# Second wide layer of a graph network begun inside the first one's sweeps

### What is the reference?

```python
def _gcn_conv(x, src, dst, norm, W, b, n_nodes):
    h = x @ W
    msg = h[src] * norm[:, None]
    out = jax.ops.segment_sum(msg, dst, num_segments=n_nodes)
    return out + b
...
h = jax.nn.relu(_gcn_conv(x, src, dst, norm, W1, b1, n))
h = jax.nn.relu(_gcn_conv(h, src, dst, norm, W2, b2, n))
h = _gcn_conv(h, src, dst, norm, W3, b3, n)
return h @ Wl + bl
...
# SAGE
summed = jax.ops.segment_sum(x[src], dst, num_segments=n_nodes)
h_neigh = summed / jnp.maximum(deg, 1.0)[:, None]
return x @ W_self + h_neigh @ W_neigh + b
...
x = _layernorm(x + _L0_gnn_ref(...), axis=-1)
x = _layernorm(x + _L1_gnn_ref(...), axis=-1)
x = _layernorm(x + _L2_gnn_ref(...), axis=-1)
x = _layernorm(x + _L3_gnn_ref(...), axis=-1)
```

### What was edited?

The second wide stage, ("gcn", 0), gets the scheme that the SAGE stage had. Its units are made (`dense`, `dense_unit`) during the sweeps of "start"; its first sweep now covers blocks 5 to 8, and 33 of its 49 chunks run in front of the last sweep of "start". That last sweep is loaded without the wait on the load two before. From its second sweep on "start" takes its left operand from the features in place and no longer from copies made by ScalarE. The two stages' features and sums lie in different halves of the side buffers. In ("gcn", 2), the SAGE units in front of the last sweep are interleaved with the early chunks. SAGE takes its chunks in the new order, `EARLY_ORDER`; `early_units`, `early_units_of`, `early_chunk` and `early_spell` are the SAGE helpers renamed.

```diff
-SAGE_BANKS = (((0, 1, 2),), ((4, 5, 6),), ((5, 6, 7), (0, 1, 2)), ((5, 6, 7),))
-SAGE_FIRST = UC
-SAGE_LAPS = 4
-SAGE_PART = 1 + SAGE_LAPS * LAP
-SAGE_SWEEPS = ((5, 4, 0), (9, 4, 4), (2, 3, 0), (0, 2, 4))
+DENSE_BANKS = ((0, 1), (4, 5), (5, 6), (5,))
+SAGE_BANKS = (((0, 1, 2),), ((4, 5, 6),), ((5, 6, 7),), ((5, 6, 7),))
+EARLY_ORDER = tuple(range(5 * UC, CHUNKS)) + tuple(range(UC, 5 * UC)) + tuple(range(UC))
+EARLY_LAPS = 4
+EARLY_PART = 1 + EARLY_LAPS * LAP
+EARLY_SWEEPS = ((5, 4, 0), (9, 4, 4), (2, 3, 0), (0, 2, 4))
...
+LEADS = (("start", None), ("gcn", 2))
+AFTERS = (("gcn", 0), ("sage", 0))
+
+
 def sweeps_of(name, arg):
 
-    return DOWNWARD if (name, arg) in (("start", None), ("gcn", 2)) else SAGE_SWEEPS if name == "sage" else SWEEPS
-
-
-def sage_units():
+    return DOWNWARD if (name, arg) in LEADS else EARLY_SWEEPS if (name, arg) in AFTERS else SWEEPS
...
-        self.inputs += has("gcn", "enc")
+        self.inputs += has("gcn", "enc") if (name, arg) not in AFTERS else 0
...
+    def region(k):
+
+        return 1 if 0 < k < SAGE_STAGE else 0
+
+    def sums_to(k):
+
+        return side[1 - region(k)]
+
     def summed(k):
 
-        return side[1] if k <= SAGE_STAGE else side[0]
-
-    def sums_to(k):
-
-        return side[1] if k < SAGE_STAGE else side[0]
+        return sums_to(k - 1) if k else None
 
     def parts_of(k):
 
-        return halves[0] if k < SAGE_STAGE else halves[1]
+        return halves[region(k)]
+
+    def features_of(k):
+
+        return side[region(k)].rearrange("p (c f) -> p c f", f=D)
...
+                rest = (name, arg) in AFTERS and sweep == 0
+                if used > CHUNKS and not rest:
                     sp.wait_ge(s["chunk_used"], used - CHUNKS + 1)
-                if added and (name, sweep) == ("gcn", SPLIT):
-                    e0, columns = SAGE_SWEEPS[0][0] * BANK, SAGE_SWEEPS[0][1] * BANK
-                    for place in range(SAGE_PART):
+                if (name, arg) in LEADS and sweep == SPLIT:
+                    e0, columns = EARLY_SWEEPS[0][0] * BANK, EARLY_SWEEPS[0][1] * BANK
+                    laps = LAPS * SPLIT
+                    for place in range(EARLY_PART):
                         slot = LAP if place == 0 else (place - 1) % LAP
                         if place:
                             sp.wait_ge(s["chunk_used"], used + place - LAP + 1)
-                        sp.dma_start(ring[:, slot, 0:columns], table[ds(sage_chunk(place) * P, P), e0:e0 + columns]) \
+                        if place == 2 and k == 0:
+                            sp.wait_ge(landed[LAP], 16 * (sweep + 1))
+                        if place > 2 and k == 0:
+                            sp.wait_ge(landed[(place - 3) % LAP], 16 * (laps + (place - 3) // LAP + 1))
+                        sp.dma_start(ring[:, slot, 0:columns], table[ds(early_chunk(place) * P, P), e0:e0 + columns]) \
                             .then_inc(landed[slot], 16)
-                    used += SAGE_PART
...
+                    used += EARLY_PART
+                    sp.wait_ge(s["chunk_used"], used - EARLY_PART + 1)
...
-                if k == 0:
+                if k == 0 and sweep < SPLIT:
...
+                still = wide and (k == 0 and sweep > 0 or of is not None)
                 pe.wait_ge(landed[slot], arrivals)
-                if wide:
-                    pe.wait_ge(s["chunk_set"], c + (base.used - USED0 + 1))
+                if wide and not still:
+                    pe.wait_ge(s["chunk_set"], c + (base.copied + 1))
...
-                        lhs = chunk32[:, slot32, :] if wide else half(held, part, u_)[:, w_ * P:(w_ + 1) * P]
+                        lhs = features_of(1 if of else 0)[:, c, :] if still else \
+                            chunk32[:, slot32, :] if wide else half(held, part, u_)[:, w_ * P:(w_ + 1) * P]
...
+            def dense(j, ahead):
+
+                n = early_units().index(j)
+                if n >= 2:
+                    pe.wait_ge(s["products_read"], ahead.read + n - 1)
+                for c in range(UC):
+                    ins = pe.matmul(psum[:, dense_bank(j), c * D:(c + 1) * D],
+                                    summed(1)[:, j * BANK + c * P:j * BANK + (c + 1) * P], wt["W1"], start=True, stop=True)
+                ins.then_inc(s["products"], 1)
...
+            elif (name, arg) == ("gcn", 0):
+                for place in range(EARLY_PART, CHUNKS):
+                    if place == EARLY_PART:
+                        pe.wait_ge(s["sum_dve"], base.sum_dve)
+                        for j in early_units_of(SPLIT):
+                            dense(j, base)
+                    early_spell(place, base, (name, arg))
...
-                        units = sage_units_of(sweep - 1)
-                        for i_, j in enumerate(units):
-                            sage_products(j, ahead, 2 if i_ else 1)
-                            if i_:
-                                sage_turned(units[i_ - 1], ahead, before, 2 if i_ > 1 else 1)
-                        sage_turned(units[-1], ahead, before, 2)
-                        pe.wait_ge(s["seconds_read"], ahead.seconds + sage_units().index(units[-1]) + 1)
-                        for place in range(SAGE_PART):
-                            sage_spell(place, ahead)
-                    part = SAGE_LAPS if early and sweep == SPLIT else 0
+                        units = early_units_of(sweep - 1)
+                        for place in range(EARLY_PART):
+                            u, rest = divmod(place, UC)
+                            if not rest and 0 < u <= len(units):
+                                sage_turned(units[u - 1], ahead, before)
+                            if not rest and u < len(units):
+                                sage_products(units[u], ahead)
+                            early_spell(place, ahead, ("sage", 0))
+                    if lead_in and sweep > 1:
+                        pe.wait_ge(s["products_read"], ahead.read + sum(n for _, n, _ in DOWNWARD[:sweep - 1]))
+                    if lead_in and sweep == SPLIT:
+                        pe.wait_ge(s["sum_dve"], base.sum_dve)
+                        units = early_units_of(sweep - 1)
+                        for place in range(EARLY_PART):
+                            if place % UC == 0 and place // UC < len(units):
+                                dense(units[place // UC], ahead)
+                            early_spell(place, ahead, AFTERS[0])
+                    part = EARLY_LAPS if (early or lead_in) and sweep == SPLIT else 0
...
+                    if lead_in:
+                        units = early_units_of(sweep - 1) if sweep < SPLIT else ()
+                        for lap in range(LAPS):
+                            for u in range(LAP):
+                                chunk(lap * LAP + (u + 1), u, sweep, 16 * lap + 16 * (laps + 1))
+                            if lap == 0 and units:
+                                pe.wait_ge(s["sum_dve"], base.sum_dve)
+                            if lap < len(units):
+                                dense(units[lap], ahead)
+                        lap = LAPS
                     if early and sweep < SPLIT:
...
-                    if wide and sweep:
+                    if wide and sweep and k:
...
+            def dense_unit(j, ahead):
+
+                n = early_units().index(j)
+                dve.wait_ge(s["products"], ahead.products + n + 1)
+                ps = bank_nm(dense_bank(j))
+                for c in range(UC):
+                    ins = dve.scalar_tensor_tensor(out=work[:, c, :], in0=ps[:, c, :],
+                                                   scalar=dinv_w[:, j * UC + c:j * UC + c + 1], in1=row["b1"],
+                                                   op0=ALU.mult, op1=ALU.add)
+                ins.then_inc(s["products_read"], 1)
+                dve.wait_ge(s["products_read"], ahead.read + n + 1)
+                dve.scalar_tensor_tensor(out=nodes(features_of(1), j), in0=work, scalar=0.0,
+                                         in1=spread(dinv_w[:, j * UC:(j + 1) * UC]), op0=ALU.max,
+                                         op1=ALU.mult).then_inc(s["features_set"], 1)
+                dve.wait_ge(s["features_set"], ahead.features + n + 1)
...
+                    if k == 0 and sweep:
+                        for j in early_units_of(sweep - 1):
+                            dense_unit(j, bases_before(stages, 1))
```

More of the change, by code:

```diff
@@ L626, in last_layer, with early_units, early_units_of @@
     return last
+LEADS = (("start", None), ("gcn", 2))
+AFTERS = (("gcn", 0), ("sage", 0))
 def sweeps_of(name, arg):
-    return DOWNWARD if (name, arg) in (("start", None), ("gcn", 2)) else SAGE_SWEEPS if name == "sage" else SWEEPS
-def sage_units():
+    return DOWNWARD if (name, arg) in LEADS else EARLY_SWEEPS if (name, arg) in AFTERS else SWEEPS
+def early_units():
     return [j for sweep in range(len(DOWNWARD)) for j in range(DOWNWARD[sweep][0], sum(DOWNWARD[sweep][:2]))]
```

(107 more changed lines are left out.)

### What does the profiler show before the change?

One profiled execution on the slowest core, in us unless ns is written; L12 is line 12 of the kernel. 1 busy time (PEld: TensorE's weight loads), 2 busy tenths in 40 slices (PEclk: granted clock), 3 DMA queues, 4 the chain that ended last, 5 costly groups with the idle time before them and its releaser, 6 DMA issues.

```text
span 5385.5 us, 76385 instructions
## 1 busy us (share of the span) xinstructions
PE 4764.6 (88%) x25659; PEld 2546.8 (47%) x25659; DVE 1670.8 (31%) x3025; ACT 1429.9 (27%) x2731; POOL 2486.6 (46%) x1708
## 2 busy tenths in 40 slices
PE   3555555899939999999999999999999999999999
PEld 3555555444414444444455444544444444444454
DVE  9999999200001000110051101303112031120642
ACT  7899999200001111111120001202012020120320
POOL 4888888878888888888888300000000000000000
PEclk7666665899979999999999999999999999999999
DMA  9999997799849999999989787686776858768477
GB/s 330 341 339 338 327 342 179 196 330 299 251 80 312 277 300 286 299 274 299 287 232 272 218 301 231 198 286 198 257 244 194 287 193 262 244 193 287 150 237 248
DMA packets 793342, 1402.43 MB, mean 260 GB/s; under 512 B 269332, under 2 KB 514024, under 8 KB 761832
## 3 DMA queue, kind: packets, MB, share of 16 engines
q1 hardware_dynamic: 553036, 1342.90, 75.5%
q0 software_dynamic: 225792, 0.70, 7.9%
q10 hardware_dynamic: 14364, 56.99, 2.9%
HBM read 1160.09 MB, written 240.26 MB: 260 GB/s over the span
## 4 chain that ended last, share of the span: by engine, by line
PE 68%; POOL 6%; issue 2%; DMA 1%; DVE 1%; SPq 0%; ACT 0%; POOLq 0%; ACTq 0%; DVEq 0%
PE psum L994 57%; POOL W_adj L604 6%; PE psum L944 2%; PE psum L946 2%; DMA arena<-W_adj 1%; PE psum L951 1%; PE psum L948 1%; PE psum L928 1%; PE psum L1032 1%; PE psum L976 0%; PE psum L924 0%; PE psum L1066 0%; SPq L845 0%; PE psum L1086 0%; PE psum L1070 0%
## 5 line engine op out<-in xcount | busy, mean ns | idle before, releaser
L994 PE MATMUL psum<-arena 128*128 128x512 f16 (+3 forms) x14014 | 3683.9, 423 | 109.1 <-issue 74.9
L994 PEld LDWEIGHTS psum<-arena 128*128 (+2 forms) x14014 | 1666.6, 123 | 2070.7 <-issue 974.6
L604 POOL DMA_INDIRECT W_adj<-arena x784 | 1213.5, 1548 | 277.8 <-issue 246.7
L604 POOL DMA_INDIRECT C_adj<-arena x784 | 1217.6, 1553 | 243.0 <-issue 243.0
L821 POOL TENSOR_TENSOR arena<-arena 128x512 f32 (+1 forms) x13 | 21.8, 1676 | 1692.6 <-DVE arena L1520 1692.6
L552 PE MATMUL psum<-arena 128*128 (+1 forms) x6664 | 224.4, 167 | 432.0 <-DVE arena L498 409.1
L472 DVE TENSOR_SCALAR_CACHE_REDUCE arena<-arena 128x2048 bf16<-128x2048 f32 (+5 forms) x294 | 572.0, 2008 | 0.0
L304 ACT ACTIVATE arena<-arena 128x1280 bf16<-128x1280 f32 (+4 forms) x490 | 426.6, 880 | 91.4 <-PE psum L558 32.5
L552 PEld LDWEIGHTS psum<-arena 128*128 128x128 bf16 x6664 | 214.0, 104 | 446.2 <-issue 399.5
L312 ACT ACTIVATE arena<-arena 128x1280 bf16<-128x1280 bf16 (+4 forms) x490 | 424.2, 866 | 0.0
L1760 DVE COPY arena<-psum 128x512 f32<-128x512 f32 (+1 forms) x39 | 23.2, 654 | 1230.9 <-PE psum L1032 974.9
(11 more groups left out here) (265 smaller groups left out, 2575.1 us busy)
## 6 DMA issues: line engine op xcount, KB each, us to landing
arena<-C_adj SPq DMA_DIRECT2D x637, 384.0 KB
arena<-C_adj SPq DMA_DIRECT2D x441, 512.0 KB
arena<-W_adj SPq DMA_DIRECT2D x196, 1024.0 KB
arena<-W_adj SPq DMA_DIRECT2D x196, 768.0 KB
arena<-C_adj SPq DMA_DIRECT2D x294, 288.0 KB
W_adj<-arena SPq DMA_DIRECT2D x24, 3200.0 KB
W_adj<-arena SPq DMA_DIRECT2D x24, 3072.0 KB
arena<-W_adj SPq DMA_DIRECT2D x98, 576.0 KB
```

The costliest lines, as they stand in the source:

```text
L604: return pool.indirect_dma_start(table, bass.IndirectOffsetOnAxis(idx[:, t:t + 1], 0), values[:, of:of + 1], None, compute_op=ALU.add)
L994: ins = pe.matmul(psum[:, bank + b, 0:width], lhs, ring[:, slot, b * BANK:b * BANK + width], start=begin and part == 0, stop=False, skip_g ...
```

### How long did it take before?

| | |
|---|---|
| time, median of 3 | 5384.65 us (5381.8 to 5387.12) |
| profiled execution, its own time | 5387.19 us |
| its span | 5385.5 us |
| TensorE (PE) busy | 4764.6 us, 88% |
| VectorE (DVE) busy | 1670.8 us, 31% |
| ScalarE (ACT) busy | 1429.9 us, 27% |
| GpSimd (POOL) busy | 2486.6 us, 46% |
| mean granted TensorE clock | 0.917 of full speed |
| indirect adds to W_adj / C_adj | 784 each, 1548 / 1553 ns mean |

### What was predicted before the run?

It took TensorE in the sweeps and, twice, GpSimd's indirect adds as bounds. About 100 us of lead, capped by C_adj, would leave 47.5 us: 5384.65 - 47.5 = 5337 us, range 5326 to 5349.

### What happened to the run time?

New time over old: 0.9891, so faster.

The changed kernel takes 5325.81 us (median of 4 runs, 5321.14 to 5329.08) against 5384.09 us: ratio 0.9891, 95% interval 0.9874 to 0.9908, or 58.3 us saved.

The account below looks back on a forecast made before the run.

Parts of the forecast that it names:

- filled gap: Before the first wide layer's last sweep: 33 early chunks, 113 us, would fill TensorE's 74.9 us wait for W_adj adds.
- The way to a slower kernel, through slower adds: Early loads beside the last W_adj adds delay C_adj over 50 us, giving about 5397 us; chance of slower 0.02.
- The size of the lead: TensorE would reach the third graph layer's last sweep at about 2973 us instead of 3082.
- the W_adj part: From about 1483 us through the first wide layer's last sweep: 145 - 162 + 117 = 100 us of lead.
- interleaving the SAGE units: Before the third graph layer's last sweep, interleaved SAGE units would add some 9 us to the lead.
- The cap by C_adj: Third graph layer's last sweep needs all C_adj adds, landed by about 3026 us; TensorE must wait some 50 us.
- The price of the restart: Third graph layer's last sweep, from a cold ring and fallen clock, would take 34 us, against 25 before.
- the sum at the cap: Third graph layer's last sweep would end near 3060 us instead of near 3107.5, a gain of 47.5 us.
- what follows unchanged: Everything behind the third graph layer's last sweep would stay unchanged, so the 47.5 us gain reaches the end.

### Why was the prediction right in its mechanism and short by 11 us?

The main cause of the outcome: TensorE gets far ahead, and then the adds of C_adj, which GpSimd makes at its own pace until about 3018 us, decide when the third graph layer's last sweep may start. The wait there is 76.7 us. With the last 4 batches of C_adj adds left out the changed kernel took 5254.18 us instead of 5325.81, while the kernel before, with the same adds left out, stayed at 5383.73 us. So the change makes a lead worth 129.6 us, of which 58.3 us arrive. Behind the lead stands the filled gap: in the kernel before TensorE stood still for 74.9 us until the last W_adj add had landed, and now it does the next layer's chunks there. With the last W_adj sweep loaded as before, the changed kernel took 5328.12 us, so the gain does not hang on the deep loads. The interleaved SAGE units were not run alone; by the trace they are 10.6 us of the lead.

Point by point:

- **The filled gap: right.** TensorE no longer stands still for 74.9 us while W_adj is finished; between 1500 and 1550 us it is busy for 50 of 50 us at full clock. The early loads beside the adds did not slow GpSimd: 29 instructions in those 50 us, as before. The way to a slower kernel, through slower adds, was not taken.
- **The size of the lead: too small, and without effect.** I had TensorE reach the last C_adj sweep at 3082 us before and at 2973 us after, 109 us of lead. It came at 3078.6 us before and at 2946.1 us after, 132.5 us of lead. The early chunks in front of that sweep are 33 x 4 x 2 = 264 matmul records. In the kernel before they start at 3019.33 us, and with 62.89 / 280 = 0.2246 us each they end at 3078.6 us; the 280 records that I had taken for them, to 3082.2 us, hold 16 of the last sweep. The count agrees: that sweep has 49 x 2 = 98 records, 28 in the row of 292 below and 70 behind it. In the changed kernel the last 136 of the 264 end at 2946.1 us. Before, then after:

```profile
3019.33 66.52 PE L994 MATMUL psum<-arena 128*128 128x512 f16 x292 [0.69 <-ACT arena L1334]
```

```profile
2916.61 29.52 PE L1020 MATMUL psum<-arena 128*128 128x512 f16 x136
```

  Of the 23.5 us that I had too little, 13 came in front of the gap: the third sweep of the first wide stage ended at 1470.6 us instead of 1483.4. That is no effect of the change; in the kernel before with deep loads alone, the same sweep ended at 1461.1 us. The edge preparation in front of the stages ended at different times in kernels that do not differ there, as the first matmul behind it shows in the profile of before and in that of before with fewer C_adj adds (in the four other kernels it came at 964.2 to 968.3 us, so the profile of before is the late one):

```profile
L898 PE MATMUL psum<-arena x2: 421/487/553, 982.9 to 983.2; 128*128 128x128 f32 x2
```

```profile
L901 PE MATMUL psum<-arena x2: 275/311/347, 968.1 to 968.3; 128*128 128x128 f32 x2
```

  15 us between two preparations with the same code did not reach the end, since the wait for W_adj took them up: it was 74.9 us in the first and 92.0 us in the second. The rest: 9 in the W_adj part (109 for my 100), and 1.6 because interleaving the SAGE units gave 10.6 us (76.7 us from the first of these units to the last C_adj sweep before, 66.1 after) where I had 9.
- **The cap by C_adj: right, and the reason that the forecast came near.** Without it the same sum would have said 5384.65 - 109 = 5276 us. With measured terms it closes: before, TensorE came 54.3 us behind the landing of the last add (3078.6 - 3024.3). To this come 3.5 us by which the add began sooner and 3.0 us behind the sweep; off go 2.1 us for the first load into the empty ring and 0.6 us for the longer sweep. That is 58.1 us, and the spans differ by 58.2.
- **The price of the restart: right by luck.** I had the last C_adj sweep at 34 us after the wait and at 25 before. It took 33.2 us from the landing of the last add, and before it took 30.5 us (3078.6 to 3109.1), not 25: both ends of my 25 were misread. The restart costs 2.7 us, not 9.
- **The step that failed: the terms of the sum at the cap were mis-sized.** The sum let the last add land at 3026 us and the last C_adj sweep end at 3026 + 34 = 3060 us, where it had ended at 3107.5, and held all that follows unchanged: 47.5 us of gain, where the spans show 58.2. The range, 11 us down and 12 up, had no room for this. The largest error is the landing of the last add, at 3020.7 us and not at 3026, and three small terms went the same way. (1) The last add: by its start at 3021.2 and a landing 3.06 us after the start it would have been 3024.3, 1.7 us sooner than I had it. (2) It began at 3017.66 in the changed kernel, 3.5 us earlier. That is scatter as far as the runs tell: 3014.7 in the changed kernel with the old throttle, 3021.1 in the kernel before with deep loads; and with fewer adds the changed kernel's last add began later than that of before, 2901.1 against 2897.7. (3) I took 3107.5 us as the end of the sweep before, but it is the start of its last matmuls:

```profile
3107.50 1.61 PE L994 MATMUL psum<-arena 128*128 128x512 f16 x6 [0.15 <-DMA arena<-C_adj]
3109.80 0.49 PE L1005 MATMUL psum<-arena 128*128 128x128 f32 x2 [0.69 <-ACT arena L1437]
```

```profile
3022.81 10.80 PE L1020 MATMUL psum<-arena 128*128 128x512 f16 x34 [76.67 <-DMA arena<-C_adj]
...
3049.18 4.75 PE L1020 MATMUL psum<-arena 128*128 128x512 f16 x16 [0.30 <-DMA arena<-C_adj]
3054.62 0.49 PE L1041 MATMUL psum<-arena 128*128 128x128 f32 x2 [0.69 <-ACT arena L1502]
```

  The timelines of before and after say that the sweep ends at 3109.1 and 3053.9 us: 1.6 us more on the side of before. The sweep itself, from the landing of the last add (3020.7) to 3053.9, took 33.2 us where I had estimated 34. (4) I called what follows unchanged, and it was 3.0 us shorter: 5385.5 - 3109.1 = 2276.4 us before, 5327.3 - 3053.9 = 2273.4 after. In the changed kernel with the old throttle it was 5326.0 - 3050.9 = 2275.1, and in the kernel before with deep loads 5354.0 - 3079.8 = 2274.2, so this too looks like scatter; its cause stays open. Together 1.7 + 3.5 + 1.6 + 0.8 + 3.0 = 10.6 us, of the 10.7 that were missing. None of them points to a mechanism that the sum lacked.

One thing stays open. The changed kernel with fewer C_adj adds gave 5248.26, 5249.09, 5259.27 and 5260.17 us, in two pairs 11 us apart, where the other kernels stay within some 8 us. With both waits gone nothing is left to take up the scatter of the preparation; that would explain it, but only the run of 5249.09 us was profiled, so it is argued and not shown. It may also be why this run came 10 us short of its forecast.

### What carries over to other kernels?

Before a gain on one engine is added up to the end, look for the next point where the path must meet work that runs at its own pace. The slack at that meeting point (here 54 us, from 3024.3 to 3078.6) is about the most that a change in front of it can bring; what the change saves behind it comes on top, and the cost of starting again after the wait goes off. Two changes whose leads exceed the slack together do not add: the deep loads alone bring 30 us and the rest of the change without them 55 us, but both together bring 58. Read such a cap from ends, not from starts of the last row; count the records of a row before taking its end for the end of a stage; and give the cap the scatter that the producer itself has.

A wait also hides variation: once it is removed, differences far ahead of it can reach the end.

### What did the runs show of the hardware?

The restart after 76.7 us of idling costs little. The granted clock is 0.50 during the wait, 0.64 in the mean of 3020 to 3030 us and 1.00 from 3030 us on; the whole last sweep takes 31.1 us from its first matmul, against 30.5 us (3078.6 to 3109.1) when TensorE came to it running. In the four kernels where it came running the sweep took 29.3 to 30.8 us, and in the two where it had waited 31.0 and 31.1 us. So the lower clock costs at most about 2 us, and 2.1 us more go by until the first load has landed.

With the throttle, at most two loads are on their way; a 256 KB load took 2.6 to 3.5 us, and a chunk came every 70.8 / 49 = 1.4 us. With loads bound only by the free slots of the ring the sweep ran without a wait, 45.23 / 49 = 0.92 us for a chunk.

An indirect add is busy on GpSimd for 1.55 us, and its data land 3.06 us after its start. The Trainium skill ("Perfetto Trace Analysis", section "DMA Instruction — SWDGE (GPSIMD)") says that the profiler's end of such an instruction is the end of descriptor generation and not of the data movement. The trace agrees: the row of the last add ends 1.5 us before its data have landed.
